# A Fourier tokenizer re-laid from (row parity, channel) lanes to (row quarter, channel) lanes, with its matmuls on 32-wide tiles

**Trace summary.** How to read it: one execution, slowest core, us unless ns; L and a number is a source line. 1 busy time by engine, 2 the same in 40 slices (tenths; PEclk the granted TensorE clock), 3 DMA queues, 4 the chain that set the end, 5 groups by cost and what they waited for, 6 DMA issues and landing times. The chain is left out here.

```text
span 8502.4 us, 129544 instructions
## 1 busy us (share of the span) xinstructions
PE 7525.9 (89%) x41286; PEld 3794.4 (45%) x41286; DVE 5704.9 (67%) x11527; ACT 2182.8 (26%) x3702; POOL 48.9 (1%) x43
## 2 busy tenths in 40 slices
PE   6888886899999789999969999994888888888888
PEld 5544444655555555555554222222444443443443
DVE  4799996588888568888846777775554554554554
ACT  3221122211111221111122222222334334333333
POOL 0000000000000000000000000000000000000000
PEclk8999998899999899999979999997999999999999
DMA  7655556766666776666675444441000000000000
GB/s 215 140 127 125 124 123 154 217 187 183 188 187 184 193 201 188 187 184 183 186 208 148 117 121 122 122 121 49 1 3 1 3 3 1 3 3 3 1 3 2
DMA packets 641906, 958.16 MB, mean 113 GB/s; under 512 B 527656, under 2 KB 531312, under 8 KB 582902
## 3 DMA queue, kind: packets, MB, share of 16 engines
q1 hardware_dynamic: 641560, 953.75, 42.4%
HBM read 622.20 MB, written 344.28 MB: 114 GB/s over the span
## 5 line engine op out<-in xcount | busy, mean ns | idle before, releaser
L603 PE MATMUL abank<-inv_basis,mode_tile 128*128 128x512 f32 x2048 | 1022.2, 623 | 163.4 <-DMA mode_tile<-m_modes 153.9
L985 DVE TENSOR_TENSOR work<-inv_copy,abank 128x512 f32<-128x512 f32 x1024 | 657.1, 683 | 576.7 <-ACT inv_copy L860 576.2
L665 PEld LDWEIGHTS gbank<-fwd_basis,turned 128*128 128x128 f32 x6368 | 745.8, 193 | 369.9 <-issue 221.5
L665 PE MATMUL gbank<-fwd_basis,turned 128*128 128x128 f32 x6368 | 821.8, 283 | 51.4 <-ACT turned L868 51.4
L634 PE MATMUL zbank<-arena,conv_bd 128*64 128x512 f32 x3072 | 817.6, 611 | 3.0 <-DVE mixed L1187 2.2
L1016 DVE TENSOR_TENSOR arena<-zbank,work 128x512 f32<-128x512 f32 x1024 | 701.3, 685 | 132.1 <-PE zbank L638 120.7
L636 PE MATMUL zbank<-arena,conv_bd 128*64 128x504 f32 x3072 | 780.6, 587 | 0.0
L638 PE MATMUL zbank<-arena,conv_bd 128*64 128x504 f32 x3072 | 779.9, 586 | 0.0
L1018 DVE SCALAR_TENSOR_TENSOR arena<-arena 128x512 f32<-128x512 f32 x1024 | 708.5, 692 | 35.4
L603 PEld LDWEIGHTS abank<-inv_basis,mode_tile 128*128 128x128 f32 x2048 | 365.1, 196 | 530.8 <-issue 480.7
L860 ACT ACTIVATE inv_copy<-abank,conv_bias 128x512 f32<-128x512 f32 x256 | 175.9, 687 | 1548.3 <-PE abank L603 1548.3
(11 more groups left out here) (348 smaller groups left out, 9441.9 us busy)
## 6 DMA issues: line engine op xcount, KB each, us to landing
h_rows<-arena SPq DMA_DIRECT2D x192, 1024.0 KB, 15.4
arena<-h_rows SPq DMA_DIRECT2D x192, 1024.0 KB, 6.0
arena<-h_rows SPq DMA_DIRECT2D x384, 496.0 KB, 8.7
m_modes<-mixed SPq DMA_DIRECT2D x64, 1024.0 KB, 6.7
mode_tile<-m_modes SPq DMA_DIRECT2D x512, 128.0 KB, 4.3
g_modes<-modes_out SPq DMA_DIRECT2D x192, 256.0 KB
arena<-x_slots SPq DMA_DIRECT2D x192, 194.9 KB
arena<-g_modes SPq DMA_DIRECT2D x36, 1024.0 KB, 11.1
```

The lines of the kernel that those rows point to most:

```text
L603: last = nc.tensor.matmul(abank[px][:], mode_tile[u][:, 2 * px + k, :, :].rearrange("p a c -> p (a c)"), inv[:, 2 * px + k, :], start=True ...
L665: last = nc.tensor.matmul(gbank[u][:, 128 * k:128 * k + 128], turned[q][:, k // 2, k % 2, b, :], fwd[:, 2 * q + b, k, :], start=(q == 0 an ...
L985: nc.vector.tensor_tensor(inverse[:, 2 * k + part, :], inv_copy[k][:], abank[1][:], op)\
```

**Timings so far.**

| what | value |
| --- | --- |
| time, median of 3 | 8500.3 us |
| span of the profiled execution | 8502.4 us |
| PE busy | 7525.9 us (89%) |
| DVE busy | 5704.9 us (67%) |
| ACT busy | 2182.8 us (26%) |
| DMA moved | 958.16 MB, 641906 packets |
| HBM read / written | 622.20 MB / 344.28 MB |
| tokenizer | until about 5760 us of the span |

**Computes.**

```python
h = concat([grid, x], -1) @ P_w + P_b              # (128, 64, 64, 32), then channels first
for i in range(4):
    h_ft = rfft2(h)
    w_c  = spec_wr[i] + 1j * spec_wi[i]
    out_modes = einsum('bixy,ioxy->boxy', h_ft[:, :, :16, :16], w_c)
    spec = irfft2(out_modes, s=(64, 64))
    conv = conv3x3(h, conv_w[i]) + conv_b[i]       # 32 channels to 32, 'SAME'
    h = leaky(spec + conv)                         # slope 0.01
out = leaky(h @ Q1_w + Q1_b) @ Q2_w + Q2_b         # one value a pixel
```

**Change tried.**

- A lane of the convolution's output, of the new rows and of what follows is now (row quarter p, channel); the free dimension holds (image, parity) times 512 pixels. Rows are loaded once, on (image, parity, channel) lanes, and no more three times with a shift of a row.
- The convolution of a pair is 48 matmuls of 64 x 32 (both parities in, one parity out) and 48 of 32 x 32 (the neighbouring row of the other parity), where it was 24 of 128 x 64. The output is 4 banks at once.
- The inverse transform is 64 matmuls of 128 x 32 by 128 columns, where it was 4 of 128 x 128 by 512. The forward transform is 64 of 128 x 32 by 128 columns, where it was 16 of 128 x 128 by 128. Both have the row parity in their basis, so the twiddle of the mix weights goes and spectra are half as large.
- The mix has 8 steps of 32 matmuls (64 x 128 by 64 columns), where it had 16 steps of 16 (128 x 128 by 128 columns). A step's weights need one sign multiplication on DVE, where ACT and DVE had four operations each for one kx.
- DVE works on 1024 elements a lane in most operations where it worked on 512; the number of elements is the same. The copy of the modes goes from DVE (four strided copies) to ACT (one).
- In the head, Q1 is 16 matmuls of 32 x 32 by 512, where it was 4 of 128 x 128 by 512. The token output is written by ACT, no more by DVE.

The diff, cut to its core:

```diff
-        zbank = [pb("zbank0"), pb("zbank1")]
-        tbank = [pb("tbank0"), pb("tbank1")]
-        gbank = [pb("gbank0"), pb("gbank1")]
-        abank = [pb("abank0"), pb("abank1")]
+        zb, ab, tb = pb("zbank", 4), pb("abank", 2), pb("tbank", 2)
+        gb = zb[:, 3, :]
+        mix_lo = [zb[:, 0:2, :], ab[:, 0:2, :]]
+        mix_hi = [zb[:, 2:4, :], tb[:, 0:2, :]]
...
         def sp_h_rows(sp, u, n):
-            pair = h_dram[bass.ds(n, 1), :, :, :, :]
-            sp.dma_start(rows_in[u][32:96, :, :], pair.rearrange("a g s c n -> (s c) (a g) n")).then_inc(rows_loaded[u], 16)
-            sp.dma_start(rows_in[u][0:32, :, COLS:PIX],
-                         pair[:, :, 1, :, 0:PIX - COLS].rearrange("a g c n -> c (a g) n")).then_inc(rows_loaded[u], 16)
-            sp.dma_start(rows_in[u][96:128, :, 0:PIX - COLS],
-                         pair[:, :, 0, :, COLS:PIX].rearrange("a g c n -> c (a g) n")).then_inc(rows_loaded[u], 16)
+            for h in range(2):
+                at = COLS + PIX // 2 * h
+                sp.dma_start(rows_in[u][:, at:at + PIX // 2].rearrange("c (p x) -> c p x", p=4),
+                             h_in[bass.ds(n, 1), h, :, :, :].rearrange("n c p x -> (n c) p x")).then_inc(rows_loaded[u], 16)
...
-            for px in range(2):
-                last = nc.tensor.matmul(abank[px][:], mode_tile[u][:, 2 * px + k, :, :].rearrange("p a c -> p (a c)"),
-                                        inv[:, 2 * px + k, :], start=True, stop=True)
+            for s in range(2):
+                for k in range(4):
+                    for p in range(4):
+                        last = nc.tensor.matmul(ab[32 * p:32 * p + 32, s, 128 * k:128 * k + 128], mode_tile[u][:, k, a, :],
+                                                inv[:, k, s, 128 * p:128 * p + 128], start=True, stop=True)
...
-            for a in range(2):
-                nc.tensor.matmul(out[a], conv_bd[:, 1, :], src[a], start=True, stop=False)
-            for a in range(2):
-                nc.tensor.matmul(out[a][:, :, 1:COLS], conv_bd[:, 0, :], src[a][:, :, 0:COLS - 1], start=False, stop=False)
-            for a in range(2):
-                last = nc.tensor.matmul(out[a][:, :, 0:COLS - 1], conv_bd[:, 2, :], src[a][:, :, 1:COLS],
-                                        start=False, stop=True)
+            for so in range(2):
+                if so == 1 and kind != "last":
+                    pe.wait_ge(g_ready, ET + n - 1)
+                    pe.nop(nofuse=True)
+                for dx, out, src in SHIFTED:
+                    for p in range(4):
+                        for a in range(2):
+                            part = slice(64 * a, 64 * a + 64)
+                            nc.tensor.matmul(section(zb[32 * p:32 * p + 32, 2 * a + so, :])[:, :, :, out],
+                                             conv_t[part, dx, so, :], moving(part, p, 0, src), start=(dx == 1), stop=False)
+            for dx, out, src in SHIFTED:
+                for p in range(4):
+                    for a in range(2):
+                        for s in range(2):
+                            part = slice(32 * (2 * a + s), 32 * (2 * a + s) + 32)
+                            last = nc.tensor.matmul(section(zb[32 * p:32 * p + 32, 2 * a + 1 - s, :])[:, :, :, out],
+                                                    conv_t[part, dx, 2, :], moving(part, p, -1 if s else 1, src),
+                                                    start=False, stop=(dx == 2))
...
-            for k in range(4):
-                for b in range(2):
-                    last = nc.tensor.matmul(gbank[u][:, 128 * k:128 * k + 128], turned[q][:, k // 2, k % 2, b, :],
-                                            fwd[:, 2 * q + b, k, :], start=(q == 0 and k == 0 and b == 0),
-                                            stop=(q == 1 and k == 3 and b == 1))
+            for p in range(4):
+                for s in range(2):
+                    for x in range(2):
+                        for a in range(2):
+                            at = 32 * (2 * a + x)
+                            last = nc.tensor.matmul(by_mode(gb[at:at + 32, 0:256])[:, :, :, q, :],
+                                                    turned[q][:, x, 2 * a + s, 32 * p:32 * p + 32],
+                                                    fwd[:, p, 2 * x + q, s, :], start=(q == 0 and p == 0 and s == 0),
+                                                    stop=(q == 1 and p == 3 and s == 1))
...
+                for a in range(8):
+                    pe.wait_ge(uv_ready, 8 * l + a + 1)
+                    pe.nop(nofuse=True)
+                    pe_need(pe, mixed_act, 8 * l + a - 1)
+                    pe_need(pe, mixed_dve, 8 * l + a - 1)
+                    for y in range(MY):
+                        for px in range(2):
+                            part = slice(64 * px, 64 * px + 64)
+                            bank = (mix_hi if px else mix_lo)[a % 2][:, y // 8, :]
+                            last = nc.tensor.matmul(bank[:, 64 * (y % 8):64 * (y % 8) + 64].rearrange("p (r o) -> p r o", r=2),
+                                                    g_img[part, :, 16 * a + y], uv[a % 2][part, :, y, :], start=True, stop=True)
...
+                for k, a in enumerate((1, 0)):
+                    half = slice(1024 * a, 1024 * a + 1024)
+                    nc.vector.scalar_tensor_tensor(out=rows_out[u][:, half].rearrange("p (s x) -> p s x", s=2),
+                                                   in0=zb[:, 2 * a:2 * a + 2, :], scalar=conv_bias[:],
+                                                   in1=spectral[:, half].rearrange("p (s x) -> p s x", s=2),
+                                                   op0=ALU.add, op1=ALU.add).then_inc(z_free, 1)
```

More of the change, by code:

```diff
@@ new lines, in build_tokenizer @@
+        x_modes = rows_flat_out[:, 0:8192].rearrange("p (n m) -> p n m", m=MX * MY)
+        x_rows = [ap.rearrange("p (a n) -> p a n", a=2) for ap in (rows_flat[:, 0:4160], rows_flat_out[:, 4096:8256])]
+        work = sb("work", [128, 4096])
+        inverse = work[:, 0:2048].rearrange("p (y g h x) -> p y g h x", y=2, g=4, h=2)
+        spectral = work[:, 2048:4096]
+        plane_of = [spectra[:, 2304 * t:2304 * t + 2304] if t < 7 else work[:, 0:2304] for t in range(ET)]
+        planes = [ap[:, 0:PLANE] for ap in plane_of]
@@ L112, in build_tokenizer @@
+        mode_tile = [sb(f"mode_tile{u}", [128, 4, 2, WID]) for u in range(2)]
+        fwd = sb("fwd_basis", [128, 4, 4, 2, 128])
+        inv = sb("inv_basis", [128, 4, 2, CH])
+        eye = sb("eye", [128, 128])
+        sign = sb("sign", [128, 1])
+        expand_bd = sb("expand_bd", [128, 64])
         embed_t = sb("embed_t", [128, 32])
@@ L194, in build_tokenizer, with need, pe_need, sp_need @@
         NP = PAIRS // 2
[L195 to L201, removed]
+        NZERO = ET + 2 + 7
+        LAST = LAYERS - 1
+        def need(eng, signal, value):
+            if not (isinstance(value, int) and value <= 0):
+                eng.wait_ge(signal, value)
+        def pe_need(pe, signal, value):
+            if not (isinstance(value, int) and value <= 0):
+                pe.wait_ge(signal, value)
+                pe.nop(nofuse=True)
+        def sp_need(sp, signal, value):
+            need(sp, signal, value)
+            sp.wait_ge(zeroed, NZERO)
         def over_layer(eng, body):
@@ L216, in over_head @@
             body(NP - 1)
[L218 to L234, removed]
+        is_first = lambda n: isinstance(n, int) and n == 0
@@ new lines, in body @@
+                        sp_need(sp, a_done, 2 * (layers + n))
+                        sp_load_modes(sp, 1 - u, n + 1)
+                    if not is_first(n) and not is_last(n):
+                        sp_need(sp, z_done, layers + n)
+                        rows(sp, 1 - u, n + 1)
+                    if kind == "last":
+                        if not (isinstance(n, int) and n < 3):
+                            sp_store_tokens(sp, 1 - u, n - 3)
+                        continue
+                    if not (isinstance(n, int) and n < 2):
+                        sp_store_modes(sp, u, n - 2, before)
@@ new lines, in body @@
+                    if not is_first(n):
+                        sp_store_rows(sp, 1 - u, n - 1, layers)
+                    if isinstance(n, int) and n == PAIRS - 2 and kind != "first":
+                        for w in range(2):
+                            sp.wait_ge(g_stored[w], XSTORES + 32 * (NP * l + 29))
+                            sp.wait_ge(zeroed, NZERO)
+                        sp_load_spectra(sp, EARLY)
+                        sp_load_weights(sp, l + 1, 0)
+                        sp_load_weights(sp, l + 1, 1)
@@ new lines, in sp_layer @@
+            (over_head if kind == "last" else over_layer)(sp, body)
+            if kind == "last":
+                for n in range(PAIRS - 3, PAIRS):
+                    sp_store_tokens(sp, n % 2, n)
+                return
+            if kind == "first":
```

(224 more changed lines are left out.)

1006 lines of the change are left out of this document (382 added, 624 removed).

**Predicted.** TensorE was taken to bound the middle and last loops, VectorE the first, loads and weight preparation the mix. Savings of 256, 262, 140 and 120 us make 778; 740 was kept, giving 7760 us, range 7480 to 8130.

**After the run.** Change in run time: -4.6%.

The changed kernel takes 8102.16 us (median of 4 runs, 8085.07 to 8106.72) against 8497.22 us before (median of 4 runs): a ratio of 0.9535 with a 95% interval of 0.9515 to 0.9556. That is 395 us saved, inside the range, and about half of the 740 us that the likeliest case forecast.

A forecast was written before the change was run, and what follows sets the result against it.

The forecast's parts named there:

- the likeliest case: Whole kernel: 740 us saved, kept from terms of 778 us together, for a time of 7760 us.
- Issue should not bind.: TensorE: small matmuls come at 17.0 ns a record; convolution needs 40 ns, transforms 27 ns, so issue sets no limit.
- Tiles side by side: Convolution: with eight and sixteen tiles together it falls from 12 passes to 9, or 2.6 us a pair.
- The way to end slower: Convolution: at most four small tiles together, 10.2 us more for each of 192 pairs, near 10060 us; chance of slower 0.11.
- The middle loops, 256 us forecast: Two middle pair loops, TensorE-bound: 2.0 us off each of 128 pairs, 256 us.
- The last loop, 262 us forecast: Last pair loop: Q1 falls too, from 4 passes to 2; 4.1 us for 64 pairs, 262 us.
- the handoffs of a whole pair: Pair loops: whole-pair handoffs may open small gaps, so 740 us is kept of 778.
- The first loop, 140 us forecast: First pair loop: VectorE has fewer operations and no mode copies, 2.2 us for 64 pairs, 140 us.
- The mixes, 120 us forecast: Four mixes: 512 records kept, half the traffic, hardly any weight preparation; some 30 us each, 120 us.

**Why the prediction was right in direction and range, and half of its gain missing.**

The changed kernel takes 8102.16 us, about 395 us less than before; 740 us less was forecast. The first loop, the last loop and the stretches between the loops gained 574 us together, and the two middle loops lost 157.

**The main cause of the shortfall** is a cost that was priced at nothing: fetching TensorE's instructions anew. The rebuild turns 104 matmul records a pair of the middle layers into 464, and a turn of TensorE's pair loop (two pairs) into 1900 instructions. They are fetched again at each jump back: the branch takes 3.30 to 4.96 us where the branch of a short turn takes 0.21, and the engine stands still for 3.1 to 4.8 us. After that its clock is at 1.2 GHz for part of the next convolution, which takes 7.37 us in place of 5.33 in the turn looked at. A turn took 42.0 us on average where two pairs without a gap take 35.9. With TensorE's middle layers written out without a pair loop, the same work and the same waits took 7778.47 us instead of 8102.16. With the turns made four pairs long, so that the jumps are half as many, it took 7961.7 us. With a turn of the last layer, which had no such gaps, made twice as long, the gaps appeared there, and that loop alone took 1189.8 us instead of 1108.1.

The Trainium skill says in "Runtime: NRT & Kernel Launch", section "Instruction fetch mechanics", that each engine has a memory for its instructions (2048 on TensorE), refilled in order in blocks of 16 KB (256 instructions), and that a taken branch waits for a fetch if its target is not in the current window of two blocks. This case agrees on the blocks (2.24 MB in 137 packets) and on the stall. On the size the measurement decides: jumps back over 1260 and 1479 instructions, far more than two blocks, did not wait (0.21 us); with 1644 (part of the convolution left out) every second jump waited, and with 1900 every jump, though all are under 2048.

**"Issue should not bind."** The prediction put the cost of more instructions at nothing, because small matmuls had been seen to come every 17 ns and the new ones needed to come every 27 to 40 ns. This is the step that failed. The pace itself held: the convolution's tiles came at 0.88 us a pass and the inverse at 1.77 us for 64 records (from 3403.37 to 3405.14 us). But the step did not ask what a loop costs when its body grows: about 6 us at each jump back, 320 us in the two middle loops. That the time still fell inside the stated range, near its upper end, was owed to the width of the range.

**Tiles side by side.** The forecast took 9 passes of 0.85 us for the convolution, 7.7 us. Eight and sixteen tiles do run together; the convolution took 8.57 us, since a pass of sixteen tiles costs 1.10 us. The way to end slower that the prediction named, with at most four tiles at a time and a time near 10060 us, did not occur.

**The middle loops, 256 us forecast.** They became 157 us slower. Without the pair loop they gain 162 us (1181.0 and 1179.9 us against 1261.9 and 1261.2). In their steady part a pair then takes 17.9 us where it took 19.6, 1.7 us less where 2.0 was forecast. The rest of the missing 94 us is lost outside that steady part: 64 pairs at 17.9 us make 1146 of the 1181 us of a loop, and long gaps stand in its last pairs. So the mechanism was there, smaller than forecast, and the stalls at the jumps took 320 us back.

**The last loop, 262 us forecast.** It gained 161. A pair takes 16.99 us, not 15.4: TensorE waits in each pair 1.34 us for VectorE's leaky step ahead of the second half of Q1 (the first matmul of the head), and 0.3 us for a copy by ScalarE. Over the loop (4258 to 5362 us) that makes 110 us, which is about what is missing:

```profile
PE tbank L677 <- DVE turned L1037: 90.6, 64, 3.2
PE abank L568 <- ACT inv_copy L828: 19.2, 63, 1.2
```

These are the handoffs of a whole pair from engine to engine that the prediction had put at some 40 us for all loops.

**The first loop, 140 us forecast.** It gained 212 us. VectorE is at 98.7% there (92% before), and a pair takes 14.1 us where it took 17.4. VectorE's own work fell from 15.9 to 13.9 us a pair (busy for 457.7 and for 493.7 of the 500 us from 600 to 1100), about the forecast 2.2 us; the other 1.3 us were pauses. Before, from 600 to 1300 us (40 pairs), VectorE waited for ScalarE's copy of the inverse transform, and TensorE's inverse waited for the load of the modes:

```profile
DVE work L985 <- ACT inv_copy L860: 38.9, 22, 3.1
PE abank L603 <- DMA mode_tile<-m_modes: 88.2, 37, 4.3
```

Neither wait is in the loop after (600 to 1100 us). The modes of a pair are half as many bytes now, which is the likely reason; no run isolates it. The prediction took VectorE alone to set this loop's pace and gave these pauses no price.

**The mixes, 120 us forecast.** The prediction kept the time of a mix's 512 matmul records and took off only part of TensorE's waits, 30 us for each of four mixes. The three stretches between loops gained 201 us (582.5 to 381.8). A mix there takes 71 us from its first matmul to its last where it took 155, some 253 us less for the three, and the tails and starts around it took some 50 us of that back. This term was mis-sized: a record has 64 columns in place of 128, and the 512 records keep TensorE busy for 57.6 us where they took 115.5, though the granted clock is 0.50 there and was about 0.80. The first row is the mix after the first loop before, the second the same mix after:

```profile
1435.90:1591.60 155.70, 115.45 (x512) 113.05 (x512) 62.00 (x95) 56.88 (x92) 0.00 (x0) 0.80 0.92 251
1250.50:1321.80 71.30, 57.57 (x512) 56.51 (x512) 10.94 (x13) 7.16 (x7) 0.00 (x0) 0.50 0.52 157
```

The mix ahead of the first loop, not in these figures, went from 130 to 105 us. In the mix shown the waits for weight preparation fell from 40.2 to 13.7 us. Loads still hold the stretch: TensorE waits 23.3 us for the spectra ahead of that mix (29.4 before) and 11.4 us for modes behind it.

Taken together, 719 us of the forecast 740 are found once the stalls are away (the profiled spans are 8502.4 us before and 7783.4 us with the middle layers written out). That this comes so near is partly luck: the errors of the terms cancel, as the first loop and the mixes gained more than forecast and the middle and last loops less.

**What to carry to other kernels.**

Many small tiles side by side raise TensorE's yield, but they multiply its instructions: count the instructions of a loop's turn, and look in the trace for an instruction queue that is busy inside a loop and for branch records of several us where others take 0.21. If they are there, and a gap "issue" stands at each jump back, either keep the turn short enough to stay (1479 instructions stayed here, 1644 did not always) or jump less often; on a stretch where TensorE binds, each jump cost some 6 us with the slower clock behind it. Where another engine binds, look there first: the first loop has VectorE as its limit, at 98.7%.

**What the runs showed of the hardware that was not expected.**

- A jump back over 1900 instructions cost 3.1 to 4.8 us of idle TensorE (the branch record took 3.30 to 4.96 us, against 0.21 us over 1479 or 1260), and the granted clock was 0.77 over the 7.30 us after it, against 1.00 in the same convolution of the other pair.
- A turn of 1644 instructions was not fetched at every jump but at every second one (a gap each 70.6 us, mostly 9 packets of 16 KB from gap to gap).
- Straight-line code for 64 pairs, with 118 instruction packets in 600 us, had no gap ahead of a convolution. Two gaps of 7.4 and 6.8 us stood in the second layer's last pairs, where the DMA engines' share was 1.10; whether the loads there hold up the instructions stays open.
- Sixteen tiles of 32 x 32 took 1.10 us a pass of 512 float32 columns, eight of 64 x 32 took 0.88 us.
- The unchanged blocks after the tokenizer took from 2731 to 2785 us in the profiled executions of kernels that differ only ahead of them, with a granted clock of 0.91 in the slowest and 0.93 in the kernel before and in the changed one; this stays open.
